# A graph layer's second sweep over the edges: another order of steps, and two steps on other engines

**Profiler page.** How to read it: one execution, slowest core, us unless ns; L and a number is a source line. 1 busy time by engine, 2 the same in 40 slices (tenths; PEclk the granted TensorE clock), 3 DMA queues, 4 the chain that set the end, 5 groups by cost and what they waited for, 6 DMA issues and landing times. The chain is left out here.

```text
span 1140.3 us, 22684 instructions
## 1 busy us (share of the span) xinstructions
PE 932.3 (82%) x5515; PEld 603.1 (53%) x5516; DVE 873.7 (77%) x2260; ACT 473.3 (42%) x1431; POOL 737.5 (65%) x776
## 2 busy tenths in 40 slices
PE   4566788439999998586699999999999999999864
PEld 1133333115555554475466666666666666666643
DVE  7875553327777777794599999999989999999867
ACT  3344444203233332365255455454454554545520
POOL 5777777757777776000677777777777777777710
PEclk9676798859999999899799999999999999999996
DMA  9655656647777777012878788888888787888602
GB/s 334 253 196 199 232 226 242 237 141 214 215 212 215 213 212 185 1 65 101 290 242 244 246 241 245 245 241 243 242 242 248 233 247 244 242 241 245 190 1 93
DMA packets 130320, 239.33 MB, mean 210 GB/s; under 512 B 58068, under 2 KB 70906, under 8 KB 130140
## 3 DMA queue, kind: packets, MB, share of 16 engines
q0 software_dynamic: 39840, 164.07, 43.3%
q1 hardware_dynamic: 90044, 74.39, 23.2%
q10 hardware_dynamic: 384, 0.28, 0.1%
HBM read 184.55 MB, written 54.12 MB: 209 GB/s over the span
## 5 line engine op out<-in xcount | busy, mean ns | idle before, releaser
L888 PE MATMUL ps<-ring,aw 128*128 128x512 f32 x332 | 186.5, 650 | 20.4 <-DVE aw L836 12.6
L1250 POOL DMA_INDIRECT ring<-tab_d,ed x166 | 160.6, 967 | 63.3 <-issue 27.6
L805 POOL DMA_INDIRECT ring<-xt_d,ed x166 | 158.1, 952 | 59.7 <-issue 43.0
L1292 PE MATMUL ps<-oh,mm_sb 128*128 128x128 f32 x1328 | 184.1, 282 | 4.4 <-DVE acc L1420 4.4
L483 POOL DMA_INDIRECT slots_d<-stage,stage_pos x157 | 156.5, 997 | 47.8 <-issue 46.0
L1260 POOL TENSOR_TENSOR dot<-ring,ed 128x768 f32<-128x768 f32 x83 | 122.0, 1470 | 93.4 <-issue 71.2
L1292 PEld LDWEIGHTS ps<-oh,mm_sb 128*128 128x128 f32 x1328 | 161.0, 192 | 20.7 <-issue 13.7
L1346 ACT ACTIVATE ohs<-oh,ed 128x128 f32<-128x128 f32 x498 | 161.4, 388 | 2.1 <-DVE oh L1443 2.1
L1294 PE MATMUL ps<-ohs,mm_sb 128*128 128x384 f32 x332 | 134.7, 488 | 0.0
L1354 ACT ACTIVATE ipT<-ps 128x256 f32<-128x256 f32 x83 | 31.8, 383 | 193.5 <-PE ps L1277 193.5
L596 PE MATMUL ps<-wf,x 32*128 32x512 f32 x320 | 72.4, 832 | 48.6 <-ACT stage L525 34.9
(11 more groups left out here) (234 smaller groups left out, 1763.6 us busy)
## 6 DMA issues: line engine op xcount, KB each, us to landing
ef<-slots_d SPq DMA_DIRECT2D x83, 512.0 KB, 4.4
ilb<-f_d SPq DMA_DIRECT2D x83, 128.0 KB, 3.7
tab_d<-tabrow SPq DMA_DIRECT2D x5, 896.0 KB, 3.6
ed<-slots_d SPq DMA_DIRECT2D x166, 8.0 KB, 3.6
ring<-xt_d,ed POOLq DMA_INDIRECT x166, 3.8
ring<-tab_d,ed POOLq DMA_INDIRECT x166, 4.8
xt_d<-x SPq DMA_DIRECT2D x10, 257.0 KB, 3.3
out<-outrow SPq DMA_DIRECT2D x5, 512.0 KB, 2.8
```

The lines of the kernel that those rows point to most:

```text
L805: gp.indirect_dma_start(xg[:, c, k, :], None, xt_d[:, :], bass.IndirectOffsetOnAxis(ap=ed[:, c, k, JD:JD + 1].bitcast(I32), axis=0))\
L888: pe.matmul(ps[:, 2 * u, :], aw[:, r, k, :], xg[:, c, k, 0:D], start=(alone or k == 0), stop=(alone or k == 1))
L1250: gp.indirect_dma_start(xj[:, r, k, :], None, tab_d[:, :], bass.IndirectOffsetOnAxis(ap=ed[:, c, k, JD:JD + 1].bitcast(I32), axis=0))\
L1292: pe.matmul(psA[:, P * m:P * m + P], mm_sb[:, u, k, P * m:P * m + P], oh[:, u, k, :], start=((alone or k == 0) and m == 0), stop=False)
```

**Starting point.**

- time, median of 3: 1140.75 us (1139.82 to 1142.59)
- profiled execution: 1142.07 us, span 1140.3 us
- busy over the span: PE, DVE, ACT, POOL: 82%, 77%, 42%, 65%
- busy from 800 to 1100 us of the span: PE, DVE, ACT, POOL: 274.70, 269.76, 149.16, 213.07 us of 300
- granted TensorE clock in that stretch: 1.00, which is 2.4 GHz
- DMA share there: 0.75
- dot multiplication on POOL (L1260): x83, mean 1470 ns
- scaled one-hots on ACT (L1346): x498, mean 388 ns
- PE `inner` (L1277) waits for DVE `prod` (L1383), 800 to 1000 us: 13.6 us in 31 waits

**Computes.**

```python
ip1 = jnp.einsum('eum,eum->eu', p1[edge_dst], p1[edge_src]) / 3.0
s0 = jnp.concatenate([pd0, pd0, ip1], axis=-1)
...
w = ssp(edge_attr @ W_f1) @ W_f2 * (ssp(s0 @ W_s1) @ W_s2)
w1, w2, w3, w4 = jnp.split(w, 4, axis=-1)
x0e, x1e = split_irreps(x[edge_src])
sh0, sh1 = (edge_sh[:, 0], edge_sh[:, 1:4])
out0 = w1 * x0e * sh0[:, None] + w4 * (jnp.einsum('eum,em->eu', x1e, sh1) / jnp.sqrt(3.0))
out1 = w2[:, :, None] * x0e[:, :, None] * sh1[:, None, :] + w3[:, :, None] * x1e * sh0[:, None, None]
out = jax.ops.segment_sum(merge_irreps(out0, out1), edge_dst, num_segments=N)
```

**Patch.** The multiplications of the dot products go from one GpSimd instruction to six ScalarE copies with a scale, between the node part and the first scaled one-hots, all ahead of the logarithm. The plain one-hots go from VectorE to GpSimd, in a ring of four buffers where there were two. `products` moves from the end of VectorE's round to the place before `softplus`, `sources` on TensorE from before `factors` to the place behind `inner`, and ScalarE's node part ahead of the first scaled one-hots. GpSimd gathers first in its round. (`sums` and `scaled_rows` read `oh` by `c % R` in place of `u`.)

```diff
-        oh = sb("oh", [P, 2, 2, P], scope=sweep2)
+        oh = sb("oh", [P, R, 2, P], scope=sweep2)
...
                 def dots(g, c, n):
 
                     r, u = c % R, c % 2
-                    gp.wait_ge(xj_in[c % R], turn_of(c, n) * 32)
-                    after(gp, oh_ready, g)
-                    after(gp, msg_ready, g - 1)
-                    gp.tensor_tensor(dot[:, u, :, :, :], xj[:, r, :, P:D].rearrange("p k (m n) -> p k m n", m=3),
-                                     ed[:, c, :, DIR:DIR + SH - 1].unsqueeze(3).to_broadcast([P, 2, 3, P]), ALU.mult).then_inc(dot_mul, 1)
                     gp.wait_ge(dot_mul, g + 1)
                     gp.tensor_tensor(dot[:, u, :, 0, :], dot[:, u, :, 0, :], dot[:, u, :, 1, :], ALU.add).then_inc(dot_add, 1)
                     gp.wait_ge(dot_add, g + 1)
                     gp.tensor_tensor(dot[:, u, :, 0, :], dot[:, u, :, 0, :], dot[:, u, :, 2, :], ALU.add).then_inc(dot_ready, 1)
-                pipelined(gp, (2, dots), (0, gather), ring=U)
+
+                def one_hot(g, c, n):
+
+                    gp.wait_ge(ed2[c], n * 16)
+                    if not first(g, R):
+                        gp.wait_ge(sum_ready, upto(g - R))
+                        gp.sem_inc(issue2, 1)
+                        gp.wait_ge(oh_sh_ready, g - (R - 1))
+                    gp.sem_inc(issue2, 1)
+                    for k in range(2):
+                        ins = gp.tensor_scalar(oh[:, c % R, k, :], iota[:, :], ed[:, c, k, IL:IL + 1], None, ALU.is_equal)
+                    ins.then_inc(oh_ready, 1)
+                pipelined(gp, (0, gather), (2, one_hot), (2, dots), ring=U)
...
-                pipelined(pe, (2, inner), (4, sums(0)), (2, hidden), (4, sums(1)), (1, sources), (2, factors), ring=U)
+                pipelined(pe, (2, inner), (1, sources), (4, sums(0)), (2, hidden), (4, sums(1)), (2, factors), ring=U)
...
+                def dot_products(g, c, n):
+                    r, u = c % R, c % 2
+                    act.wait_ge(xj_in[r], turn_of(c, n) * 32)
+                    after(act, msg_ready, g - 1)
+                    for k in range(2):
+                        for m in range(3):
+                            ins = act.activation(dot[:, u, k, m, :], xj[:, r, k, P * (m + 1):P * (m + 2)], ACT.Copy,
+                                                 scale=ed[:, c, k, DIR + m:DIR + m + 1])
+                    ins.then_inc(dot_mul, 1)
...
-                pipelined(act, (2, inner_out), (3, scaled_rows((0, 1), (0, 2))), (1, node_part), (2, log_part),
+                pipelined(act, (2, inner_out), (1, node_part), (2, dot_products), (3, scaled_rows((0, 1), (0, 2))), (2, log_part),
                           (3, scaled_rows((0, 3), (1, 1), (1, 2), (1, 3))), ring=U)
...
-                def one_hot(g, c, n):
-
-                    u = c % 2
-                    v.wait_ge(ed2[c], n * 16)
-                    after(v, oh_sh_ready, g - 1)
-                    after(v, sum_ready, upto(g - 2))
-                    for k in range(2):
-                        ins = v.tensor_scalar(oh[:, u, k, :], iota[:, :], ed[:, c, k, IL:IL + 1], None, ALU.is_equal)
-                    ins.then_inc(oh_ready, 1)
-
...
-                pipelined(v, (3, one_hot), (3, weights), (4, accumulate_first), (4, target), (3, messages), (2, softplus), (0, turned_one_hot), (4, accumulate),
-                          (1, products), ring=U)
+                pipelined(v, (3, weights), (4, accumulate_first), (4, target), (3, messages), (1, products), (2, softplus),
+                          (0, turned_one_hot), (4, accumulate), ring=U)
```

More of the change, by code:

```diff
@@ L1291, in step @@
                         for m in range(4):
-                            pe.matmul(psA[:, P * m:P * m + P], mm_sb[:, u, k, P * m:P * m + P], oh[:, u, k, :],
+                            pe.matmul(psA[:, P * m:P * m + P], mm_sb[:, u, k, P * m:P * m + P], oh[:, c % R, k, :],
                                       start=((alone or k == 0) and m == 0), stop=False)
@@ L1345, in step @@
                         for k, m in which:
-                            ins = act.activation(ohs[:, u, k, m - 1, :], oh[:, u, k, :], ACT.Copy, scale=ed[:, c, k, DIR + m - 1:DIR + m])
+                            ins = act.activation(ohs[:, u, k, m - 1, :], oh[:, c % R, k, :], ACT.Copy, scale=ed[:, c, k, DIR + m - 1:DIR + m])
                         if which[-1] == (1, 3):
```

**Estimate beforehand.** It took a loop through DVE, PE and ACT as the bound; once cut, PE's order gives 5.99 us, 6.15 with gaps, against 6.50. Saving 83 x 0.35 = 29 us, less a little for DMA share, gives 1113 us, range 1098 to 1134.

**Effect.** The kernel now needs 1.1% less time.

The changed kernel took 1127.79 us (median of 4; 1125.69 to 1132.74) beside 1140.76 us for the kernel before: a ratio of 0.9892, interval 0.9862 to 0.9921, so 1.1% faster. The profiled execution has a span of 1126.7 us after 1140.3.

What follows compares the result with a forecast made beforehand.

Steps and rivals of the forecast that it cites:

- new hand-over gaps: In the changed round: some new gaps between engines, raising the summed 5.99 us to 6.15 us a round.
- The loop and its cut: Through DVE, PE and ACT: no engine is full, the loop sets the 6.50 us round; `products` ahead of `softplus` cuts it.
- The round: Where the change acts: 6.50 us falls to 6.15 us, saving 0.35 us in each of 83 rounds.
- TensorE's list in the new order: On PE: `inner`, `sources`, first sums, hidden layer, logarithm and softplus, `factors` make 5.99 us a round.
- The first sums: On PE, between `sources` and the hidden layer: booked at 1.35 us a round.
- The sources: On PE, behind `inner`: booked at 1.08 us a round, with the gap behind it.
- From the hidden layer's start to the factors' start: On PE and through ACT and DVE: hidden layer 0.70 us, then logarithm and softplus 1.44 us, for which `factors` must wait.
- The six copies: On ACT ahead of the logarithm: starts 0.29 us apart, 1.75 us in all, fitting into 1.01 plus 1.08 us, 0.3 over.
- The sources in front: On PE: `sources` ahead of the hidden layer delays it by 1.08 us, giving ACT that time for the copies.
- a register load that longer work no longer hides: The block's register load stalls ACT and PE; one of two ways to a slower kernel, chance 0.10 for slower overall.
- All 83 rounds taken as alike: Over the sweep: every round saves the same 0.35 us, so 83 x 0.35 = 29 us.
- The moves as a help to VectorE and GpSimd: One-hots leaving take 0.4 us a round from DVE, leaving about 5.6; GpSimd loses 1.47 us and gains two small comparisons.

**Why the change gave 1.1% and not the 2.4% forecast.**

The forecast was 1113 us, 27.7 us less than before; the kernel took 1127.79 us, 13.0 us less. The way of the change was right, its size was not.

The main cause of the gain is the new order. Before, one loop closed every round: `prod` on VectorE, then turning it, first sums and hidden layer on TensorE, logarithm on ScalarE, softplus, and behind softplus the next `prod`. With `prod` ahead of softplus and the sources ahead of the sums that loop is cut. The kernel before with only these two steps moved had a ratio of 0.9863 (0.9822 to 0.9904), as good as the full change with 0.9892 (0.9862 to 0.9921); the full change with these two steps put back had 1.0546 (1.0515 to 1.0577), slower than the kernel before.

The shortfall has two causes. The node part and the six copies, as they stand on ScalarE ahead of the logarithm, hold a middle round at 6.23 us; with either relieved it is 6.04, so they cost 0.19 us a round, 14 us over 74 rounds. The forecast gave them nothing, but it had kept 0.16 us a round for new hand-over gaps that hardly came, so most of this error was covered by luck. And the rounds at the two ends of the sweep did not gain but grew, by 8.6 us in all, most of it a price of the new order itself.

- **The loop and its cut: right.** The forecast read it from the rows, and both halves of the change, run alone, bear it out.
- **The round: 6.15 us forecast, 6.23 measured, from 6.52 (0.29 us saved, where 0.35 was booked).** TensorE's list in the new order was put at 5.99 us and is 6.01; its terms were off and cancelled. The first sums were put at 1.35 us and take 1.63, and they took 1.63 in the kernel before as well (909.20 to 910.83), so this term was misread; with it the forecast's own sum is 6.27 us. The sources were put at 1.08 us and take 0.78, `inner` at 0.71 and takes 0.63. From the hidden layer's start to the factors' start, 2.14 us were booked by way of the logarithm, but when ScalarE is free TensorE's hidden layer and second sums, 0.59 and 1.73 us, end later.
- **The six copies were to fit ahead of the logarithm with 0.3 us over: wrong.** From their first start to the start of what follows they took the 1.75 us that were booked. Two other terms failed. The sources in front were to delay the hidden layer by 1.08 us, but it came only 0.70 us later behind the copy of the inner product (2.40 us where it was 1.70). And ahead of the node part, which now follows that copy directly, ScalarE stood idle for 0.33 us, which showed in no wait from 800 to 1000 us before. So 1.01 + 0.70 us were there for 1.75 + 0.33 us, and the logarithm started 0.82 us behind the start of the hidden layer's last matmuls, where it starts 0.43 us behind it if ScalarE is free. With the node part put ahead of the copy of the inner product, in time that ScalarE had idle, the round fell from 6.23 to 6.04 us and the kernel took 1113.05 us (ratio 0.9709, 0.9669 to 0.9749). With the six copies merged into two, which leaves out two of the three scales, it fell to 6.04 as well (0.9749, 0.9727 to 0.9770). The forecast did name a register load that longer work no longer hides as a way to a slower kernel. The step loads a block number into a register just there, but that the 0.33 us are this load was not tested by itself.
- **All 83 rounds taken as alike: wrong, and the larger part of the miss against the sum.** 0.35 x 83 = 29 us were booked. The 74 middle rounds gave 21.3 us, 4.6 less than was booked for them, and the rest of the sweep lost 8.6 where 3.2 were to be gained. The last five groups hold edges of two target blocks, and there VectorE must add the first sums before it forms messages. The sources now stand ahead of those sums, and `prod` and softplus behind the messages, so two rounds grew from 8.12 and 7.83 us to 10.45 and 10.19. With the addition behind `prod` they took 6.80 and 7.58, but TensorE's second sums then waited for the addition, 3.4 of the 6.2 us gained went again, and the kernel's time did not resolve the rest (0.9839, 0.9801 to 0.9876).
- **Of the 8.6 us, 2.5 lie behind the last `prod`, and they are mostly the clock.** From the last `prod` to the next second sums it took 6.81 us where it was 4.32. TensorE's granted clock there was 0.75 where it had been 1.00, and from `inner` to the hidden layer its steps took 1.64 us more; the other 0.85 us passed before `inner` could start. The last stretches were nearly as long with the order alone (24.9 + 56.3 us) and with the order and the gathers alone (26.3 + 56.4) as in the changed kernel (27.4 + 56.4), against 22.5 + 53.9 before. So most of the price at the end belongs to the new order and not to the moves between engines.
- **Of the 8.6 us, 1.2 lie in the first five rounds, and their cause stays open.** TensorE's granted clock was lower there (0.78 over the first five rounds, where it was 0.88), but with the order and the gathers alone these rounds took 29.0 us at a clock of 0.83, less than the 30.6 before. So neither the new order nor a lower clock must lengthen them; what ScalarE's load does there was not separated.
- **The moves as a help to VectorE and GpSimd: wrong.** The forecast counted 0.4 us a round for VectorE and a freer GpSimd, whose two new comparisons it called small; they took 1.21 us. Without the moves, with the new order and the gathers ahead of the dot products on GpSimd, the kernel took 1114.65 us (0.9742, 0.9720 to 0.9764) at 6.045 us a round. So VectorE had room for its one-hots. What the change needed besides the order was an edit that the forecast passed over: the gathers ahead of the dot products on GpSimd. Without it `prod`, which now comes sooner, waited 8.0 us in 18 waits over 200 us for rows still being gathered, and the rounds were uneven, 6.21 us in the mean.

**What to carry to other kernels.**

When a change cuts a loop between engines, ask which engine's own list is then the longest, and put nothing more on an engine that stands between two waits of that list, even if its busy share is 42%. When a step is brought forward, bring forward what feeds it: here the gathers. And time the first and last rounds by themselves; a pipeline with a special case at its end has another order of waits there.

**What the runs showed of the hardware.**

- Steps of different tile shapes overlapped less on TensorE than like ones, by starts and modelled ends. Before the change the sources' first matmul (128\*128) started at 912.77, 0.45 us before the second sums (also 128\*128) ended by the profile (912.41 + 0.81); behind the same sums the factors (32\*128) start 0.07 us before that end (911.29 against 910.55 + 0.81), and the hidden layer (128\*64) likewise (908.97 against 908.23 + 0.81). The Trainium skill says in "TensorEngine Tiling (Array Packing)", Key Properties, that a change of tiling mode, not just of tile, drains TensorE; these starts agree with it, but the ends are modelled, and no run here changed the shapes alone.
- A plain one-hot comparison of 128x128 took 616 ns on GpSimd and 281 ns on VectorE (means of the groups).
- Six ScalarE copies of 128 columns took 1.85 us; two of 384 columns, over as many elements, took 1.11 us.
- In the 7 us window that holds an idle stretch of 2.12 us, and in the next, TensorE's granted clock was 0.86 and 0.90, between its two levels of 1.2 and 2.4 GHz in the mean, and the six turns of `inner` right behind the idle stretch took 1.47 us in place of 0.87.
